# Graph attention in a four-layer graph network: one VectorE weighing for all four heads, and both TensorE row additions ahead of the head products

**Trace summary.** The page is one execution under the profiler, slowest core; times in us unless marked ns, Lnnn a source line. Parts: engine busy times, 40 slices in busy tenths (PEclk is TensorE's granted clock), DMA queues, the critical chain, the costliest instruction groups (busy, mean ns, idle before and its releaser), DMA issues.

```text
span 5408.2 us, 73842 instructions
## 1 busy us (share of the span) xinstructions
PE 3348.7 (62%) x22777; PEld 2087.7 (39%) x22779; DVE 4041.6 (75%) x6650; ACT 1883.5 (35%) x2462; POOL 3905.6 (72%) x2525
## 2 busy tenths in 40 slices
PE   1322222222221566777633577769999999899999
PEld 1322222222220222222333322225444445799998
DVE  5798989898884998999899899982512111677766
ACT  1000000000001446999744599970001110533334
POOL 0388888888888888999888889984066650577785
PEclk6555555555556777999755799989999999999999
DMA  9622222222225994343699534348785677354444
GB/s 408 222 1 1 1 1 1 1 1 1 1 1 147 353 343 115 104 109 91 190 326 327 159 103 109 91 110 282 257 274 190 222 233 270 112 148 145 149 142 107
DMA packets 507289, 790.27 MB, mean 146 GB/s; under 512 B 294189, under 2 KB 389788, under 8 KB 469400
## 3 DMA queue, kind: packets, MB, share of 16 engines
q1 hardware_dynamic: 336886, 750.71, 41.9%
q0 software_dynamic: 164128, 35.36, 9.0%
q10 hardware_dynamic: 6146, 2.68, 0.2%
HBM read 603.67 MB, written 165.59 MB: 142 GB/s over the span
## 4 chain that ended last, share of the span: by engine, by line
POOL 25%; PE 24%; DVE 20%; issue 17%; DMA 9%; ACTq 2%; ACT 2%; DVEq 1%; POOLq 0%; SPq 0%
PE PS L793 19%; POOL edge_weight_and_count L722 16%; POOL feature_major L781 9%; DVE tiles L1838 7%; DVE feature_major L1778 5%; DMA tiles<-edge_weight_and_count 5%; DVE tiles L1831 4%; DMA copies_then_records<-edge_count 3%; PE PS L970 1%; ACTq L1305 1%; PE PS L1166 1%; PE PS L1182 1%; DVE feature_major L1618 1%; DVE tiles L1618 1%; ACTq L1302 0%
## 5 line engine op out<-in xcount | busy, mean ns | idle before, releaser
L743 POOL DMA_INDIRECT sorted_edges<-record_slot,place_slot x784 | 1635.3, 2086 | 275.4 <-issue 229.0
L722 POOL DMA_INDIRECT edge_weight_and_count<-weight_and_count,target x784 | 1234.6, 1575 | 447.5 <-issue 245.2
L781 POOL DMA_INDIRECT feature_major<-message_table,copies_then_records x480 | 576.1, 1200 | 362.7 <-DMA message_table<-node_major 216.5
L837 PE MATMUL PS<-consts,key_slot 128*128 128x128 f32 x798 | 198.1, 427 | 1026.7 <-DVE target L1641 1023.1
L793 PE MATMUL PS<-tiles,node_major 128*128 128x448 f32 (+1 forms) x2100 | 816.1, 547 | 9.7 <-ACT node_major L1284 9.7
L793 PE MATMUL PS<-tiles 128*64 128x392 f32 (+1 forms) x3200 | 630.4, 515 | 282.2 <-DVE tiles L1838 281.3
L1838 DVE SCALAR_TENSOR_TENSOR tiles<-tiles,copies_then_records 128x1568 f32<-128x1568 f32 (+1 forms) x400 | 698.7, 1781 | 13.7 <-ACT tiles L1401 12.9
L1778 DVE SCALAR_TENSOR_TENSOR feature_major<-tiles,s,feature_major 128x1600 f32<-128x1600 f32 (+3 forms) x384 | 679.3, 1847 | 16.6 <-ACT tiles L1348 16.3
L762 POOL DMA_INDIRECT paired_edges<-copies_then_records,edges x328 | 327.4, 998 | 353.3 <-issue 309.1
L837 PEld LDWEIGHTS PS<-consts,key_slot 128*128 128x128 f32 x798 | 154.8, 223 | 1048.9 <-DVE target L1641 1045.1
L793 PEld LDWEIGHTS PS<-tiles,node_major 128*128 128x128 f32 (+1 forms) x2100 | 399.0, 193 | 386.5 <-issue 371.9
(11 more groups left out here) (376 smaller groups left out, 4900.2 us busy)
## 6 DMA issues: line engine op xcount, KB each, us to landing
tiles<-edge_weight_turned SPq DMA_DIRECT2D x72, 1568.0 KB, 8.2
tiles<-edge_count SPq DMA_DIRECT2D x72, 1568.0 KB, 8.0
tiles<-edge_weight_and_count SPq DMA_DIRECT2D x48, 1600.0 KB
edge_weight_and_count<-feature_major SPq DMA_DIRECT2D x48, 1568.0 KB, 39.4
copies_then_records<-edge_count SPq DMA_DIRECT2D x192, 392.0 KB
tiles<-edge_weight_and_count SPq DMA_DIRECT2D x48, 1536.0 KB
feature_major<-types_and_sources SPq DMA_DIRECT2D x119, 512.0 KB
edge_weight_turned<-feature_major SPq DMA_DIRECT2D x48, 768.0 KB, 11.0
```

The lines of the kernel that those rows point to most:

```text
L722: nc.gpsimd.indirect_dma_start(out=edge_d, out_offset=bass.IndirectOffsetOnAxis(ap=idx[:, s, a:a + 1], axis=0), in_=pay[:, s, a, :], in_of ...
L743: nc.gpsimd.indirect_dma_start(out=rec_d, out_offset=bass.IndirectOffsetOnAxis(ap=place_slot[:, s, a:a + 1], axis=0), in_=rec_slot[:, s, a ...
L781: nc.gpsimd.indirect_dma_start(out=msg[i % GATHERED][:, a, :], out_offset=None, in_=table_d, in_offset=bass.IndirectOffsetOnAxis(ap=rec[:, ...
```

**Timings so far.**

| | before |
|---|---|
| median of 3 runs | 5411.96 us (5406.67 to 5420.78) |
| profiled execution, its own time | 5410.02 us |
| its span | 5408.2 us |
| TensorE busy, whole span | 3348.7 us (62%) |
| VectorE busy | 4041.6 us (75%) |
| ScalarE busy | 1883.5 us (35%) |
| GpSimd busy | 3905.6 us (72%) |
| first attention stretch, 2095 to 2671 us: TensorE, VectorE, ScalarE busy | 417.48, 550.18, 527.85 us of 576 |
| second, 3030 to 3596 us: the same | 411.44, 546.66, 515.86 us of 566 |
| granted TensorE clock in the two stretches | 0.95 and 0.97 |

**Computes.**

```
def gat_layer(x, W, a_s, a_d, b, src, dst):
    h = (x @ W).reshape(-1, H, C)
    al_src = jnp.einsum('nhc,hc->nh', h, a_s)
    al_dst = jnp.einsum('nhc,hc->nh', h, a_d)
    e = jax.nn.leaky_relu(al_src[src] + al_dst[dst], NEG_SLOPE)
    m = jax.ops.segment_max(e, dst, num_segments=N)
    m = jnp.where(jnp.isfinite(m), m, 0.0)
    w = jnp.exp(e - m[dst])
    denom = jax.ops.segment_sum(w, dst, num_segments=N)
    alpha = w / jnp.maximum(denom[dst], 1e-16)
    msg = h[src] * alpha[:, :, None]
    out = jax.ops.segment_sum(msg, dst, num_segments=N)
    return out.reshape(-1, H * C) + b
```

**Modification.** In VectorE's iteration the two calls of `weigh` (two heads each, the first as soon as heads 0 and 1 were exponentiated, the second after the next iteration's `logits`) become one call over four heads, after `logits` and after all four exponentials. TensorE adds both rows of the next iteration ahead of both `attend` calls; before, the order was row 0, heads 0 and 1, row 1, heads 2 and 3. The semaphore `w_made` counts one step per iteration where it counted two.

```diff
@@ SyncE, load of the count block
-                        sp.wait_ge(S("w_made"), t * 2 + (2 * base + 2))
+                        sp.wait_ge(S("w_made"), t + (base + 1))
@@ TensorE, attend
-                    pe.wait_ge(S("w_made"), t * 2 + (2 * NT * m + g + 5))
+                    pe.wait_ge(S("w_made"), t + (NT * m + 3))
@@ TensorE, body
+                        for h in range(2):
+                            if ahead:
+                                add_row(*to, h)
                         for g in range(2):
-                            if ahead:
-                                add_row(*to, g)
                             attend(m, t, c, k, g)
@@ VectorE
-            dve.nop().then_inc(S("w_made"), 4)
+            dve.nop().then_inc(S("w_made"), 2)
@@ VectorE, weigh
-                def weigh(g, t, c):
+                def weigh(t, c):
                     n = rows_of(t)
-                    part = U[c % 3][0:n, 2 * g:2 * g + 2, :]
-                    v.scalar_tensor_tensor(part, part, 1.0, B[c % 2][0:n, :].unsqueeze(1).to_broadcast([n, 2, AW]),
+                    part = U[c % 3][0:n, :, :]
+                    v.scalar_tensor_tensor(part, part, 1.0, B[c % 2][0:n, :].unsqueeze(1).to_broadcast([n, HEADS, AW]),
                                            ALU.min, ALU.mult).then_inc(S("w_made"), 1)
@@ VectorE, body
-                        dve.wait_ge(S("exp_e"), t * 2 + (2 * NT * m + 4))
-                        dve.wait_ge(S(f"block_in{c % 2}"), (k * 3 + c // 2) * 16 + 16)
-                        if isinstance(t, int) and t == 0 and q:
-                            copy_sums(q - 1)
-                        weigh(0, t, c)
                         if not (isinstance(t, int) and t == NT - 1):
                             logits(q, t + 1, (c + 1) % 6)
                         elif q + 1 < AQ:
                             dve.wait_ge(S(f"rows_in{(q + 1) % 2}"), 16 * 3 * (2 * layer + (q + 1) // 2 + 1))
                             logits(q + 1, 0, (c + 1) % 6)
+                        if isinstance(t, int) and t == 0 and q:
+                            copy_sums(q - 1)
+                        dve.wait_ge(S(f"block_in{c % 2}"), (k * 3 + c // 2) * 16 + 16)
+                        dve.wait_ge(S("exp_e"), t * 2 + (2 * NT * m + 4))
                         dve.wait_ge(S("exp_made"), t * 2 + (2 * NT * m + 2))
-                        weigh(1, t, c)
+                        weigh(t, c)
```

**After the run.** New time over old: 1.0605, so slower.

The changed kernel takes 5742.77 us, median of 8 runs (5735.98 to 5758.06), where the kernel before took 5416.37 us beside it. The ratio is 1.0605 (95% interval 1.0588 to 1.0623): slower by 326 us. The forecast was 5545 us.

The account below looks back on a forecast made before the run. A loop through VectorE, TensorE and ScalarE was to bound the attention at 5.98 us an iteration against 5.29 before: 0.69 x 200 = 138 us more, less a little, giving 5545 us. No range was given; chance of slower 0.90.

Parts of the forecast that it names:

- VectorE bounds the attention before the change: Both attention stretches: VectorE runs without a gap, two weighings and two logits every 5.29 us.
- Merging saves the fixed part of one instruction, 0.2 us: VectorE's weighing: one call saves 0.2 us once an iteration, own work falls to 5.1 us, at best 40 us in all.
- A circle over two iterations sets the time: Attention: weighing, products, row addition to exponential, ScalarE's six operations and semaphores take 11.95 us for two iterations, 5.98 for one.
- The old loop had slack, as only half a weighing and half the products stood in it: Attention before the change: the loop through three engines held only half a weighing and half the products, so had slack.
- Products of four heads, 2.85 us: TensorE's link in the attention loop: products of all four heads take about 2.85 us, 1.47 for two heads.
- the lower clock as a risk upward: TensorE in attention: longer idle pieces and a granted clock under 0.95 and 0.97 would lengthen the products; no size given.
- The rival, that three buffers give the circle enough slack: Attention: engines run ahead, VectorE stays the bound at 5.1 us, about 5375 us; chance of faster 0.06.

**Why the prediction had the direction right and the size wrong.**

**The main cause.** The merged weighing, with the rows added ahead of the products, ties VectorE, TensorE and ScalarE into a circle that spans two iterations and takes up to 14.38 us, 7.19 us an iteration, where VectorE alone set 5.29 us before. One half of the excess is this circle as such, the other is TensorE's clock: in each pair of iterations the first set of products starts after 3.8 us of idle time and runs wholly or in part at the lower level (a granted clock of 0.51, 1.2 GHz, in one turn read from the trace), for 5.1 us in that turn instead of 2.8. The measured shares, each against the kernel before as run beside it: the change costs 326 us; with TensorE kept busy by added matmuls of zeros it costs 155 us (5574.4 against 5419.2). So the slow clock is worth 171 us and the circle at full clock 155 us, a little under half. The trace alone gives nearly the same: the slow sets average 4.69 us where the others take 2.85, and 1.84 us in each of 100 pairs is 184 us. With the rows added two iterations ahead, so that the circle spans three iterations, the merged weighing costs 46 us (5465.0 against 5419.2).

**VectorE bounds the attention before the change: right.** It had 5.29 us of work in each iteration and no gaps, and the rows showed it.

**Merging saves the fixed part of one instruction, 0.2 us: too high.** One call over four heads takes 3.42 us, and the next operation starts 3.35 us after it; two calls together had taken 3.40 us of VectorE's time. Merging saved 0.05 us, or 10 us over 200 iterations. The fixed part had been worked out by comparing the weighing with the logits, which are another use of the instruction with other operands, and so was not the weighing's own.

**A circle over two iterations sets the time: right.** The forecast chain was weighing, all products, row addition, ScalarE's six operations, 11.95 us. The trace shows that chain in that order with nothing else in it. With the clock kept up, the weighings came 12.05 us apart for two iterations, and the kernel took 155 us more than before; 138 had been summed, less a little. When the merged weighing was combined with the old order of the rows, the circle closed over one iteration, 11.54 us long, and the kernel took 6638.6 us. With the rows moved ahead and two weighings kept, the attention was as long as before. Both the order of the list on TensorE and the merging are needed to understand the time.

**The old loop had slack, as only half a weighing and half the products stood in it: right, but little.** In the kernel before, the second row addition stood behind the products of heads 0 and 1, so its loop closed over one iteration. The exponential that starts at 2306.17 us ended at 2307.08, and the weighing that needs it began at about 2307.32 (2305.62 + 1.70, an estimate from the pitch of two calls). That is 0.24 us of slack in 5.29.

**Products of four heads, 2.85 us: this term was mis-sized, and it is the step that failed.** It measured 5.11 us from the start of the products to the row addition behind them, in the turn of 14.38 us. It is the whole difference of that turn but for 0.2 us: 14.38 - 11.95 = 2.43, of which 5.11 - 2.85 = 2.26. The prediction named the lower clock as a risk upward but left it out of the sum. The rows for a better sum were there. In the kernel before, TensorE waited at most 1.7 us in one piece for a weighing and was granted 0.97 (2095 to 2650 us); where it worked in short bursts, in the stage between the two attentions, it waited 4.3 us in the mean for data (208.1 us, 48 times) and was granted 0.59 (2640 to 3050 us). The predicted circle itself says that TensorE must wait for ScalarE and then for a 3.3 us weighing: gaps of the second kind. Half speed for every second set of products would have been 2.8 us more for two iterations, an estimate of 5545 + 280 = 5825 us from the rows of before. That is on the high side: the slow sets took 4.69 us in the mean, 1.84 more than 2.85, and not twice as long.

The Trainium skill, page "TensorE: Matmul & The Clock Gate", section "What's actually happening", says that the throttled state is the default and activity releases it, with two levels and none between. The traces agree: 0.51 inside one set of products and 1.00 inside the next. The same page's section "Loop structure matters more than you think" says that the loop nest decides whether matmuls stay warm. Here the place of a small operation in TensorE's list was enough: with the row additions one iteration earlier the granted clock between 2090 and 2640 us was 0.94 instead of 0.82.

**Why the pairing matters.** The second set of products of a pair was ready late and follows the first at once, so it runs at full clock (1.00 in the set read, and all 34 whole sets of this kind between 2300 and 2800 us took 2.85 us), while nearly all idle time collects in front of the first. Ten matmuls of zeros in each iteration filled and spread that idle time, and TensorE's waits for a weighing were 1.6 us at most between 2150 and 2700 us. That adding work made the kernel 168 us faster shows that the idle time and the clock after it, not the amount of work, were in the way.

**The rival, that three buffers give the circle enough slack: wrong.** The buffers were not what bound: the exponentials waited for the row addition, 370 us in all. Setting the row additions one iteration earlier, with the same three buffers, gave the slack.

**What the forecast did not look at.** In the kernel before, GpSimd sorts the edge list beside the attention and finishes late enough for VectorE to wait 89 us for it, a wait that TensorE's work covers. Slowing the attention hid this: in the changed kernel the sort was through at 3389 us, long before the attention ended, and the stages behind kept their length. The two variants measured that kept the attention near its old speed were exposed to it. With only the rows moved ahead and two weighings kept, the attention took the same time, the sort ended 104 us later, and the kernel took 5532.0 us, 113 us more than before. That GpSimd's sort is the late link is shown by the waits: VectorE's for the sorted edges grew from 89 to 186 us. Most of the delay is one GpSimd copy of 128x14 numbers, which took 136.5 us instead of 5.4 at most; it ended in VectorE's first gap after 266 us without one. That the missing gap is the reason fits this trace and was not tested.

**What to carry to other kernels.**

When a step merges two calls of one engine, draw the chain from that call through every in-order list it touches and back to itself, and divide its length by the number of iterations it spans; if that exceeds the busiest engine's work, the merge costs time whatever it saves. Price TensorE's links in such a chain at the clock that the new gaps will be granted, read from a stage of the same trace with gaps of that length, and not at the clock of the kernel before. An engine list that issues the small operation the others wait for one iteration earlier can break the chain at no cost in buffers; here it took the cost of the merge from 326 to 46 us, and not to a gain.

**What the runs showed of the hardware.**

A set of 16 matmuls at 128x392 f32 took 2.85 us at a granted clock of 1.00 and 4.37 to 5.50 us after 3.8 to 4.0 us of idle time; kernels whose waits for a weighing were short kept a granted clock of 0.96 to 0.97 (only the rows moved, gaps of about 1.5 us and 2.0 at most; the matmuls of zeros added, gaps up to 1.6 us). Matmuls of zeros by zeros kept the clock up.

GpSimd's sort operations follow VectorE's rhythm in part of the time. With only the rows moved, in a stretch of two weighings and two logits without gaps, GpSimd did one operation in each 5.29 us, 4.99 us long with 0.30 us between, for many in a row. Under the same rhythm of VectorE in the kernel before, eight in a row from 3163.83 us took 1.4 to 1.7 us. In the kernel with the merged weighing and the old row order, where VectorE idled for 6.2 us in a row, the same operation took 0.98 us there. From the timeline with only the rows moved:

```profile
3121.38 4.99 POOL L743 DMA_INDIRECT sorted_edges<-record_slot,place_slot  x1 [0.30 <-issue]
3126.67 5.00 POOL L743 DMA_INDIRECT sorted_edges<-record_slot,place_slot  x1 [0.30 <-issue]
```

and with the merged weighing and the old order:

```profile
2314.95 0.98 POOL L743 DMA_INDIRECT sorted_edges<-record_slot,place_slot  x1 [0.30 <-issue]
...
2316.24 0.98 POOL L743 DMA_INDIRECT sorted_edges<-record_slot,place_slot  x1 [0.31 <-issue]
```

The Trainium skill, page "SBUF — State Buffer", section "Who interferes with whom", says that a VectorE instruction with two SBUF inputs contends with a GpSimd instruction that reads SBUF, and that one of them then waits for the other's end. The weighings and logits have two such inputs, and the lengths above fit it; no run here took the inputs away to test it. The copy of 136.5 us goes further: it lay across some 105 VectorE instructions of 1.8 us at most, so it was not a wait for the end of one of them. Three other GpSimd operations of over 15 us ended at a gap of VectorE or just behind it: 24.47 and 17.74 us with only the rows moved, 32.95 us with the rows two iterations ahead. GpSimd's spans are rough in this profile, and each of these is from one execution.
